# Latents by token: one F32R selection out of the latent stack in place of F32 products with the tokens

## What was changed

The latents by token are no longer the F32 product of the tokens `xnT` with `wlat`. They are the F32R product of the latent stack, its 96 rows as the weights, with a constant matrix `both` of 96 x 32: the unit matrix, zeros, the unit matrix. It adds the high and the low part of each latent and turns them. The product waits for the low latents (`lat_lo_done`) and no longer for the copied tokens, and stands after the latents on TensorE: ahead of the transposed scores of block 1. On ScalarE its copy is apart from that of the high latents, behind it, and ahead of the exponentials of block 1. The second half of the queries, which overwrites the bank, waits for this copy.

```diff
+        both = sb("both", [KS, C], F32R)
...
                 def high_latents(b, u):
                     act.wait_ge(lat_ready, b + 1)
-                    act.activation(Ls[u][0:KS, :], banks[0][0:KS, 0:L], ACT.Copy)
+                    act.activation(Ls[u][0:KS, :], banks[0][0:KS, 0:L], ACT.Copy).then_inc(lat_hi_done, 1)
+
+                def copy_tokens(b, u):
+                    act.wait_ge(tok_ready, b + 1)
                     act.activation(Ln[u][:, :, :].rearrange("p s c -> p (s c)"), banks[0][:, L:L + QT * C],
-                                   ACT.Copy).then_inc(lat_hi_done, 1)
+                                   ACT.Copy).then_inc(tok_copied, 1)
...
                     exps(i, 0, u)
                     if ahead >= 2:
                         high_latents(i + 2, (u + 2) % NBUF)
+                        copy_tokens(i + 2, (u + 2) % NBUF)
                     exps(i, 1, u)
...
                 normalize(0)
+                dve.tensor_copy(both[0:C, :], ident[0:C, 0:C])
+                dve.memset(both[C:2 * C, :].bitcast(F32), 0.0)
+                dve.tensor_copy(both[2 * C:KS, :], ident[2 * C:KS, 2 * C:KS]).then_inc(both_done, 1)
...
-                def latents_by_token(b):
-                    pe.wait_ge(xT_copied, b + 1)
+                def latents_by_token(b, u):
+                    pe.wait_ge(lat_lo_done, b + 1)
                     for s in range(QT):
-                        pe.matmul(banks[0][:, L + s * C:L + s * C + C], xnT[:, s * P:s * P + P], wlat[:, :],
-                                  start=True, stop=True)
+                        ins = pe.matmul(banks[0][:, L + s * C:L + s * C + C], Ls[u][0:KS, s * P:s * P + P], both[:, :],
+                                        start=True, stop=True)
+                    ins.then_inc(tok_ready, 1)
...
+                        if t == 1 and ahead >= 2:
+                            latents_by_token(i + 2, (u + 2) % NBUF)
                         if t > 0 or later(i, 1):
                             pe.wait_ge(exp_done, NG * i + t)
                         scores_T(i, t, u)
...
                             scores(i + 1, 1, u1, (0,))
-                            latents_by_token(i + 2)
                             scores(i + 1, 1, u1, (1,))
                             latents(i + 2)
                         if t == 1 and ahead >= 2:
                             if later(i, 1):
                                 pe.wait_ge(o_copied, NG * i)
                             queries(i + 2, 0)
-                            pe.wait_ge(lat_lo_done, i + 3)
+                            pe.wait_ge(tok_copied, i + 3)
                             queries(i + 2, 1)
```

More of the change, by code:

```diff
@@ L108, in preln_block @@
         wq_in, wk_in, wv_in, wo_in = [sem(f"wq_in{i}") for i in range(2)], sem("wk_in"), sem("wv_in"), sem("wo_in")
+        tok_ready, tok_copied, both_done = sem("tok_ready"), sem("tok_copied"), sem("both_done")
         lat_in, ffn_in = sem("lat_in"), sem("ffn_in")
@@ L555, in _ @@
                 high_latents(0, 0)
+                copy_tokens(0, 0)
                 high_queries(0, None)
@@ L558, in _ @@
                 high_latents(1, 1)
+                copy_tokens(1, 1)
                 high_queries(1, None)
@@ L1141, in _ @@
                 pe.wait_ge(wlat_done, 1)
-                latents_by_token(0)
                 latents(0)
@@ L1145, in _ @@
                 queries(0, 0)
-                pe.wait_ge(lat_lo_done, 1)
+                pe.wait_ge(both_done, 1)
+                latents_by_token(0, 0)
+                pe.wait_ge(tok_copied, 1)
                 queries(0, 1)
@@ L1149, in _ @@
                 transpose_x(1)
-                latents_by_token(1)
                 latents(1)
                 queries(1, 0)
-                pe.wait_ge(lat_lo_done, 2)
+                latents_by_token(1, 1)
+                pe.wait_ge(tok_copied, 2)
                 queries(1, 1)
```

## The program it belongs to

```python
x = x + attn(layernorm(x))      # x: 32 x 256 x 128
x = x + ffn(layernorm(x))

def attn(x):
    q = einsum('bld,dhk->blhk', x, Wq)            # 16 heads of 64
    latent = einsum('bld,dc->blc', x, Wkv_down)   # 32 wide
    k = einsum('blc,chk->blhk', latent, Wk_up)
    v = einsum('blc,chk->blhk', latent, Wv_up)
    a = softmax(causal(q @ k.T / 8))
    return einsum('bqhd,hdo->bqo', a @ v, Wout)

def ffn(x):     # gates: top 1 of 8 experts, only its normalised value is used
    h = gelu(einsum('nd,edh->neh', x, w1) + b1)
    return ((einsum('neh,ehd->ned', h, w2) + b2) * norm_g).sum(over experts)
```

## Baseline

| what | value |
|---|---|
| median of 3 runs | 980.14 us |
| profiled execution, its span | 976.78 us, 975.1 us |
| PE busy | 948.9 us (97%) |
| PEld busy (weight loads) | 789.3 us (81%) |
| DVE busy | 790.6 us (81%) |
| ACT busy | 642.4 us (66%) |
| POOL busy | 533.8 us (55%) |
| chain that ended last | PE 71%, DVE 18%, issue 5%, ACT 2% |
| granted TensorE clock, mean | 0.99 |

### One profiled run, no edit

How to read it: one execution, slowest core, us unless ns; L and a number is a source line. 1 busy time by engine, 2 the same in 40 slices (tenths; PEclk the granted TensorE clock), 3 DMA queues, 4 the chain that set the end, 5 groups by cost and what they waited for, 6 DMA issues and landing times.

```text
span 975.1 us, 26345 instructions
## 1 busy us (share of the span) xinstructions
PE 948.9 (97%) x8890; PEld 789.3 (81%) x8890; DVE 790.6 (81%) x3291; ACT 642.4 (66%) x996; POOL 533.8 (55%) x512
## 2 busy tenths in 40 slices
PE   7899999999999999999999999999999999999998
PEld 6778888888888888888888778888888888888886
DVE  4789999999999999999998856777777777777775
ACT  3155646565565646555564567888888888888886
POOL 2166877878687777768686755333333333333330
PEclk9699999999999999999999999999999999999999
DMA  5455555646465555646455410000000000000000
GB/s 141 99 145 130 147 144 138 161 120 176 119 159 132 132 150 124 154 122 145 114 131 128 106 30 16 12 12 11 11 11 11 11 11 11 11 11 11 11 12 22
DMA packets 80224, 81.43 MB, mean 84 GB/s; under 512 B 12180, under 2 KB 67508, under 8 KB 80116
## 3 DMA queue, kind: packets, MB, share of 16 engines
q1 hardware_dynamic: 71140, 63.23, 25.0%
q10 hardware_dynamic: 8976, 16.81, 7.3%
HBM read 7.64 MB, written 4.19 MB: 12 GB/s over the span
## 4 chain that ended last, share of the span: by engine, by line
PE 71%; DVE 18%; issue 5%; ACT 2%; DMA 1%; POOL 1%; SPq 1%; ACTq 0%; DVEq 0%; POOLq 0%
PE bank L1110 18%; PE scores_q L1103 14%; DVE scores_q L692 10%; PE bank L1039 5%; PE scores_k L1103 5%; PE bank L1050 4%; DVE qmax L692 4%; PE scores_q L1010 4%; PE scores_q L1013 3%; PE scores_k L1023 3%; PE bank L992 3%; DVE q_lo L676 3%; PE bank L1058 2%; ACT q_hi L522 2%; PE bank L976 1%
## 5 line engine op out<-in xcount | busy, mean ns | idle before, releaser
L692 DVE CUSTOM_DVE_ANT_0 scores_q<-scores_q,mask 128x128 f32<-128x128 f32 x1008 | 323.9, 392 | 19.1 <-PE scores_q L1010 17.5
L786 DVE TENSOR_TENSOR Qstack<-probs,Qstack 128x512 fp32r<-128x512 f32 x256 | 179.5, 702 | 104.3 <-ACT probs L574 102.1
L551 ACT ACTIVATE probs<-scores_k 128x1536 f32<-128x1536 f32 x126 | 183.1, 1453 | 59.2 <-PE scores_k L1025 57.3
L1110 PE MATMUL bank<-Qstack,w_hi 128*128 128x512 f32 x512 | 202.5, 396 | 1.4 <-DVE Qstack L786 1.3
L397 POOL TENSOR_SCALAR_AFFINE_SELECT probs<-probs 128x512 f32<-128x512 f32 x256 | 157.8, 643 | 43.5 <-ACT probs L551 42.3
L572 ACT ACTIVATE Qstack<-scores_q,b_col 128x512 fp32r<-128x512 f32 x192 | 132.5, 690 | 49.5 <-PE scores_q L1103 30.5
L692 DVE DVE_READ_ACCUMULATOR2_ANT qmax<- 128x1 f32 x1024 | 141.6, 138 | 0.7
L541 ACT ACTIVATE O<-bank 128x256 f32<-128x256 f32 x124 | 44.3, 383 | 144.8 <-PE bank L1039 90.0
L574 ACT ACTIVATE probs<-scores_q,b_col 128x512 f32<-128x512 f32 x192 | 130.8, 681 | 0.0
L406 POOL TENSOR_TENSOR probs<-probs 128x512 f32<-128x512 f32 x93 | 117.8, 1284 | 2.6
L1110 PEld LDWEIGHTS bank<-Qstack,w_hi 128*128 128x128 f32 x512 | 96.0, 188 | 26.4 <-ACT probs L574 2.1
(11 more groups left out here) (177 smaller groups left out, 1936.4 us busy)
## 6 DMA issues: line engine op xcount, KB each, us to landing
Qstack<-q_hi SPq DMA_DIRECT2D x248, 128.0 KB, 4.0
rdb<-rden SPq DMA_DIRECT2D x256, 64.0 KB, 2.0
Qstack<-q_lo ACTq DMA_DIRECT2D x120, 128.0 KB, 4.0
X<-in_L_attn_x_bld SPq DMA_DIRECT2D x16, 256.0 KB, 3.0
out<-probs SPq DMA_DIRECT2D x15, 256.0 KB, 2.3
w_raw<-in_L_ffn_w SPq DMA_DIRECT2D x8, 256.0 KB, 2.9
Qstack<-On SPq DMA_DIRECT2D x8, 128.0 KB, 2.4
probs<-in_L_attn_Wq SPq DMA_DIRECT2D x2, 256.0 KB, 4.0
```

Source lines behind the costliest of these rows:

```text
L551: act.activation(Pr[(NG * u + t) % PR][:, 0:PG], bank[:, :, :].rearrange("p a q -> p (a q)"), ACT.Exp).then_inc(exp_done, 1)
L692: ins = dve.tensor_tensor_reduce(part, part, late, 1.0, MASKED, ALU.add, ALU.max, qmax[:, G * t + j, min(a_, 1):min(a_, 1) + 1])
L786: dve.tensor_tensor(h_lo[k % NH], hid[k % NH], h_hi[k % NH].bitcast(F32), ALU.subtract).then_inc(hlo_done, 1)
L1110: ins = pe.matmul(sum_banks[u][:, :], ws[:, k, :], hs[k % NH], start=(k == 0 and m == 0), stop=(k == HC - 1 and m == 2))
```

## Forecast, written ahead of the run

The prediction took VectorE to set the pace in mid-batch, with little slack: 1.2 to 1.46 us times 30 batches, 36 to 44 us, plus about a microsecond at the start, gave 1020 us, range 1006 to 1028.

## Measured

Change in run time: +5.4%.

The changed kernel takes 1032.09 us (median of 4 runs, 1027.5 to 1035.95), the kernel before 979.1 us (4 runs, 977.7 to 985.8). The ratio is 1.0539, with a 95% interval of 1.0495 to 1.0584: slower by about 53 us. The profiled execution took 1035.95 us, at the upper end of the runs, and its span is 1034.2 us.

The account below looks back on a forecast made before the run.

Parts of the forecast that it names:

- The removed F32 products gain nothing, as VectorE's maxima set the pace where they stood: Before the latents, removing four F32 weight loads and passes, 0.53 us a batch, counts for nothing: VectorE was busy with maxima.
- The wait moves the scores by 1.46 us, of which 1.2 to 1.46 us a batch stays: Scores of block 1 wait for the low latents and begin 1.46 us later; 1.2 to 1.46 us a batch remains.
- The wait for the copied tokens ahead of the second half of the queries costs nothing: Before the second half of the queries, the wait for the copied tokens ends early enough to cost nothing.
- The sum of 36 to 44 us, and a start of about a microsecond: Inside the loop, 30 batches at 1.2 to 1.46 us add 36 to 44 us; the start adds about a microsecond.

## Review

### Why the prediction was right in its direction and its path, and 12 us too low

The kernel became slower by 5.4%, from 979.1 to 1032.09 us; forecast were 1020 us and a range of 1006 to 1028 us, so the measured time lies 4 us above the range. **The main cause is a wait in TensorE's fixed order:** the new products need the low latents of VectorE and stand ahead of the transposed scores of block 1, so those scores, the exponentials, the high queries and VectorE's low queries all start 1.41 us later in every batch (from the start of the low latents on VectorE to the exponentials of block 1 it was 0.29 us and is 1.70 us). Put alone into the kernel before, this wait made it 4.3% slower (1022.86 us); with the wait taken out of the changed kernel, so that the same products read the latents of the batch before, it was 0.5% slower (984.18 us).

- *The removed F32 products gain nothing, as VectorE's maxima set the pace where they stood.* The runs agree: without the wait a batch took 17.08 us, 0.19 us more than before, though four F32 weight loads (0.53 us) had given way to two (0.31 us). No run took the F32 products out alone.
- *The wait moves the scores by 1.46 us, of which 1.2 to 1.46 us a batch stays.* Right: the scores moved by 1.41 us, the usual batch grew by as much, from 16.89 to 18.30 us, and 30 times that are 42 us. Nothing came back in the rest of the batch. VectorE's waits for the high queries went from 5.8 to 46.0 us between 100 and 560 us.
- *The wait for the copied tokens ahead of the second half of the queries costs nothing.* Right in the profile: no row shows TensorE held there.
- *The sum of 36 to 44 us, and a start of about a microsecond.* This is the step that failed. It priced every batch with TensorE at the clock of the kernel before, 1.00 in this stage, and had no term for a fallen clock. In the changed kernel the granted clock from 100 to 560 us was 0.96. In 13 of the 28 batches behind the first it fell to 0.50 behind the new idle time, while the twelve products of the queries and the next scores ran; the queries' products then started every 0.21 us and no longer every 0.12 us, and such a batch took 19.27 us, 0.97 us more. With eight products whose results are not used put in the place of the wait, the batch stayed at 18.30 us, the clock at 1.00, and the kernel took 1019.32 us, what the forecast had said without the clock. So the missing term is the difference of the ratios, 1.0539 - 1.0408 = 0.0131, or about 13 us; 13 batches of 0.97 us, 12.6 us, agree with it. A smaller miss is at the start. The 0.9 us ahead of the first batch of the loop are about what was forecast, but that batch itself took 21.92 us in place of 17.86 us, 2.65 us over the 1.41 us. With the gap filled it still took 21.50 us, so the fall behind the gap explains little of it, and its cause stays open.

The Trainium skill, "TensorE: Matmul & The Clock Gate", Part 1, has the engine pass from 2.4 to 1.2 GHz by how busy it has been; the trace agrees, as the fall to 0.50 came behind a wait of 1.15 us and went away when the wait was filled. Under "Wait — 56ns, not 53.3ns?" the same page gives the spacing of products as columns over 1.2 GHz, or over 2.4 GHz and 2.5 ns more, which for 256 columns is an estimate of 213 and 109 ns; the traces show 0.21 us at the low level, and 0.12 us at the high one, a little above it.

Where the 53 us are, by the ratios: 0.5% the products with their copy, 3.5% the later start (1.0408 - 1.0053), 1.3% the clock. The later start lies in the order, not in the wait as such: with the products moved behind the scores of block 1 the kernel took 996.9 us, though TensorE still waited 0.68 us a batch for the low latents.

### What to carry to other kernels

An engine that works in a fixed order hands every wait on to all that stands behind it: ask what the next consumer on the path loses when an instruction with a later input is put ahead of it, and not only what the instruction itself costs. Where a change puts a new idle time into a TensorE that had hardly any, add a term for the clock, here 1.3% beside 3.5% of direct cost for a gap of 1.15 us a batch, and test it by filling the gap with products whose results are not used.

### What the runs showed of the hardware that was not expected

- A wait of 1.15 us in a batch of 18.3 us was enough for the clock to fall. The fall came behind the wait, when TensorE was busy again, and only in some of the batches: 13 of the 28 behind the first in the changed kernel, 8 with the wait alone. With a wait of 0.68 us in most batches, with the products behind the scores of block 1, the clock was 1.00 from 100 to 560 us, as it was with a wait of 0.20 us, the gap filled. A fall cost 0.97 us of the batch each time, and no batch without one, behind the first, took more than 18.31 us in the changed kernel.
- Over the four runs of the changed kernel the time went with the mean granted clock: 1027.5 us at 0.974, 1029.06 at 0.972, 1035.11 at 0.966 and 1035.95 at 0.963. A spread of 8 us is no sign of such falls by itself, as 11 runs of the kernel before lie between 976.13 and 984.13 us.
